# Two transformer layers on one core: a single written-out sequence of positions over blocks of both layers, 64-row maxima, rotation on transposed rows, rows moved by DMA

## The diff under test

The order of all work becomes one list of positions, made ahead of time and written out without loops. Blocks are the outer order and head groups the inner one; layer 0's four blocks come first and layer 1's block 0 last. At a position stand at most one step of maxima, one of exponentials and one V product two positions later, and any number of side jobs: normalising, projecting, rotating, the output projection, the feed-forward part and the weights of one block. The maxima lead by at least 5 positions and not by 20, the probabilities keep 3 steps and not 4. Side jobs share the PSUM banks of the maxima (two pairs) and of the exponentials (three banks) in ring order.

Maxima take 6 terms, 48 rows on each half of 64, from the same tiles that the exponentials read. Steps whose width is at most 256 put two heads of a half in one bank, for one reduction or exponential over both. The rotation acts on projected rows that are already transposed: TensorE projects twice, with weights as they are and with the two of each pair exchanged, VectorE multiplies both by cosine and sine in one instruction, and GpSimd adds them and splits the sum into three bf16 terms. Twelve DMAs for each of Q and K of a block then lay the terms out; the bf16 stacks, their transposes and their stores are gone. GpSimd also takes over most normalising, angles and the weights, beside the causal mask.

```diff
+ORDER = [(0, 0), (0, 1), (0, 2), (0, 3), (1, 1), (1, 2), (1, 3), (1, 0)]
+UNITS = [(l, b, g) for l, b in ORDER for g in range(NG)]
+STEPS = [(n, t) for n, (l, b, g) in enumerate(UNITS) for t in range(TPB * (b + 1))]
-LEAD = 20
-NSLOT = 16
+LEAD = 5
+PRSTEPS = 3
+FIXED = {
+    -1: [("stats", 0, 0), ("angle", 0, 0), ("norm", 0, 0, 0), ("sin", 0, 0), ("xt", 0, 0, 0), ("angle", 0, 1),
+         ("cos", 0, 0), ("q", 0, 0), ("k", 0, 0), ("qs", 0, 0), ("ks", 0, 0), ("v", 0, 0), ("kload", 0, 0),
...
+    18: [("wprep",)],
...
+                waiting.append((p + LAG + 3, "ffn", l, b))
...
+            for p in POSITIONS:
+                e_now, m_now, pv_now = E_AT.get(p), M_AT.get(p), PV_AT.get(p)
+                for turn in range(2):
+                    if e_now and (turn == 0 or not exp_merged(*e_now)):
+                        for pair in ((0, 1) if exp_merged(*e_now) else (turn,)):
+                            scores(*e_now, pair)
+                    if m_now and (turn == 0 or not max_merged(*m_now)):
+                        maxima(*m_now, (0, 1) if max_merged(*m_now) else (turn,))
+                    if pv_now:
+                        product(*pv_now, turn)
+                for job in SIDE[p]:
...
+        def split(eng, link, job):
...
+            link(eng.tensor_tensor(t[:, 0, :], t[:, 0, :], t[:, 1, :], ALU.add))
+            eng.tensor_copy(s[:, 0, :], t[:, 0, :]).then_inc(terms[kind], 1)
+            eng.wait_ge(terms[kind], 3 * no + 1)
+            link(eng.tensor_tensor(t[:, 1, :], t[:, 0, :], s[:, 0, :], ALU.subtract))
+            eng.tensor_copy(s[:, 1, :], t[:, 1, :]).then_inc(terms[kind], 1)
+            eng.wait_ge(terms[kind], 3 * no + 2)
+            eng.tensor_tensor(s[:, 2, :], t[:, 1, :], s[:, 1, :], ALU.subtract).then_inc(terms[kind], 1)
...
+            def load_rows(kind, dst, which, term_of, done):
...
+                            for e in range(2):
+                                at = HALF * e + DH * n
+                                sp.dma_start(dst[at:at + DH, :, :], SPL[kind][HALF * e:HALF * (e + 1), term, :])\
+                                  .then_inc(done, 16)
...
+                    for e in range(2):
+                        rows = slice(HALF * e, HALF * e + MROW)
+                        last = pe.matmul(PS[:, bank + e, at:at + w], Q[rows, b, 2 * g + pair, P * q:P * (q + 1)],
+                                         k[rows, 2 * g + pair, 0:w], start=True, stop=(c < b))
...
+                for n in range(2):
+                    last = pe.matmul(PS[:, bank + n, :], WQK[:, l, (0, 2)[kind == "k"] + n, :], XNT[:, :],
+                                     start=True, stop=True)
...
+                dve.tensor_tensor(T12[split][:, :, :], PS[:, bank:bank + 2, :], CS[:, b, :, :], ALU.mult)\
+                   .then_inc(m_read, 1)
```

More of the change, by code:

```diff
@@ L34 @@
 NB = T // BLK
-TPU = 2
-NU = NT // TPU
 HG = 4
 NG = H // HG
-ROWS = 64
-MROW = 48
-VW = 32
+NP = H // 2
+HALF = 64
+PARTS = 6
+MROW = PARTS * DH
+VC = DH + 1
+VW = 168
 HID0, HID1 = 512, 384
@@ new lines, with max_step, exp_step, max_merged @@
+STEPS = [(n, t) for n, (l, b, g) in enumerate(UNITS) for t in range(TPB * (b + 1))]
+LEAD = 5
+LAG = 2
+PRSTEPS = 3
+GATES = 1
+def max_step(n, t):
+    b = UNITS[n][1]
+    c, q = divmod(t, TPB)
+    return c, q, (BLK if c < b else P * (q + 1))
+def exp_step(n, t):
+    b = UNITS[n][1]
+    return t, P * max(0, t - TPB * b)
+def max_merged(n, t):
+    return max_step(n, t)[2] <= BLK // 2 and max_step(n, t)[0] == UNITS[n][1]
+def exp_merged(n, t):
+    return BLK - exp_step(n, t)[1] <= BLK // 2
@@ new lines, with plan @@
+E_REST = {54}
+FIRST_PREP1, FIRST_FFN = 60, 28
+E_JOBS = {"xt": 1, "v": 1, "at": 1, "maxt": 1, "turn": 1}
+M_JOBS = {"q": 1, "k": 1, "out": 1, "proj": 1, "down": 1}
+def plan():
+    side = defaultdict(list)
+    for p, jobs in FIXED.items():
+        side[p] += jobs
+    m_at, e_at, pv_at, rest = {}, {}, {}, set(E_REST)
+    m_end, e_end = {}, {}
+    free = 26
+    late_k = False
+    waiting = []
+    p = mi = ei = 0
+    last = len(STEPS)
+    while ei < last or waiting or p < max(side):
+        if mi < last:
+            m_at[p] = STEPS[mi]
+            n, t = STEPS[mi]
+            mi += 1
+            if t == TPB * (UNITS[n][1] + 1) - 1:
+                m_end[n] = p
+                side[p].append(("msplit", n))
+                side[p + 1].append(("maxt", n))
+        if ei < last and p not in rest:
+            n, t = STEPS[ei]
+            if n in m_end and p >= m_end[n] + LEAD:
+                e_at[p] = STEPS[ei]
+                pv_at[p + LAG] = STEPS[ei]
+                ei += 1
+                if t == TPB * (UNITS[n][1] + 1) - 1:
+                    l, b, g = UNITS[n]
+                    side[p + LAG].append(("keep", n))
+                    side[p + LAG + 1].append(("out", n))
+                    if g == NG - 1:
+                        e_end[l, b] = p
+                        side[p + LAG + 2].append(("at", l, b))
+                        side[p + LAG + 3].append(("proj", l, b))
+                        waiting.append((p + LAG + 3, "ffn", l, b))
+                        if (l, b) == (0, 3) and late_k:
+                            side[p + 1].append(("kload", 1, 2))
+        for todo in list(waiting):
+            at, what, l, b = todo
+            if at > p or free > p or p < (FIRST_FFN if what == "ffn" else FIRST_PREP1):
+                continue
+            if what == "prep" and b == 3 and (0, 3) not in e_end:
+                continue
+            waiting.remove(todo)
+            if what == "ffn":
+                side[p].append(("norm", l, b, 1))
+                side[p + 3].append(("xt", l, b, 1))
+                side[p + 4].append(("up", l, b, 0))
+                side[p + 5].append(("up", l, b, 1))
+                rest |= {p + 4, p + 5}
+                side[p + 7].append(("down", l, b))
+                if l == 0:
+                    waiting.append((p + 8, "prep", 1, b))
+                free = p + 6
+            else:
+                side[p].append(("norm", l, b, 0))
+                side[p + 3].append(("xt", l, b, 0))
+                side[p + 4] += [("q", l, b), ("qs", l, b), ("qload", l, b)]
+                side[p + 6] += [("k", l, b), ("ks", l, b)]
+                if b != 2 or (0, 3) in e_end:
+                    side[p + 6].append(("kload", l, b))
+                else:
+                    late_k = True
+                side[p + 7].append(("v", l, b))
+                free = p + 8
+        p += 1
+    return side, m_at, e_at, pv_at, range(-1, max(max(side), max(pv_at)) + 1)
@@ new lines, with number @@
+SIDE, M_AT, E_AT, PV_AT, POSITIONS = plan()
+JOBS = [job for p in POSITIONS for job in SIDE[p]]
+UNIT_END = {n: TPB * (b + 1) - 1 for n, (l, b, g) in enumerate(UNITS)}
+STEP_NO = {step: i for i, step in enumerate(STEPS)}
+def number(*kinds):
+    return {job: i for i, job in enumerate(j for j in JOBS if j[0] in kinds)}
+NORM_NO, XT_NO, KEEP_NO, AT_NO = number("norm"), number("xt"), number("keep"), number("at")
+PROJ_NO, DOWN_NO, OUT_NO, UP_NO = number("proj"), number("down"), number("out"), number("up")
@@ new lines, with ring_uses @@
+TERM_NO = {"qs": number("qs"), "ks": number("ks")}
+STATS_NO = {job: i for i, job in enumerate(j for j in JOBS if j[0] in ("stats", "proj") or j[:2] == ("down", 0))}
+LAST_NO = {job: i for i, job in enumerate(j for j in DOWN_NO if j[1] == 1)}
+DIAG_NO = {s: i for i, s in enumerate(s for s in STEPS if s[1] >= TPB * UNITS[s[0]][1])}
+def ring_uses():
+    e_use, m_use, e, m = {}, {}, 0, 0
+    for p in POSITIONS:
+        if p in E_AT:
+            e_use[E_AT[p]] = e
+            e += 2 if exp_merged(*E_AT[p]) else HG
+        if p in M_AT:
+            m_use[M_AT[p]] = m
+            m += 1 if max_merged(*M_AT[p]) else 2
+        for job in SIDE[p]:
+            if job[0] in E_JOBS:
+                e_use[job] = e
+                e += E_JOBS[job[0]]
+            if job[0] in M_JOBS:
+                m_use[job] = m
+                m += M_JOBS[job[0]]
+            if job[0] == "up":
+                for c in up_chunks(job):
+                    e_use[job, c] = e
+                    e += 1
+                    if job[1] == 1:
+                        m_use[job, c] = m
+                        m += 1
+    return e_use, m_use
@@ new lines, in up_chunks, with gates_free @@
+def up_chunks(job):
+    nh = (C0, C1)[job[1]]
+    return (0, 1) if job[3] == 0 else range(2, nh)
+E_USE, M_USE = ring_uses()
+BLOCK_END = {(l, b): (n, UNIT_END[n]) for n, (l, b, g) in enumerate(UNITS)}
+AT_BEFORE = {lb: sum(AT_NO[j] < AT_NO[("at",) + lb] for j in AT_NO) for lb in ORDER}
+def gates_free():
+    chunks = [(job, c) for job in UP_NO if job[1] == 1 for c in up_chunks(job)]
+    free, last = {}, {}
+    for job, c in chunks:
+        free[job, c] = last.get(c % GATES)
+        last[c % GATES] = M_USE[job, c] + 1
+    return free
@@ L63, in rope_frequencies, with exps_done, last_m_use, previous @@
+GATE_FREE = gates_free()
```

(145 more changed lines are left out.)

1487 lines of the change are left out of this document (598 added, 889 removed).

## The computation

```python
def attn(x, Wq, Wk, Wv, Wo, theta):            # theta: 2048 x 4 angles, layer 0 scales them per head by exp(log_scale)
    q, k = rotate_pairs(x @ Wq, theta), rotate_pairs(x @ Wk, theta)   # (x1 cos - x2 sin, x1 sin + x2 cos)
    s = einsum('hqd,hkd->hqk', q, k) / sqrt(8)                        # masked above the diagonal
    return (softmax(s) @ (x @ Wv)) @ Wo
x = x + attn0(layernorm(x))
x = x + gelu(layernorm(x) @ bin(w1).T + b1) @ bin(w2).T + b2          # hidden 512, weights mean|w| * sign(w)
x = x + attn1(layernorm(x))
x = x + (silu(n @ Wg.T) * (n @ Wu.T)) @ Wd.T                          # n = layernorm(x), hidden 384, int weights / 127
```

## Baseline

| | before |
|---|---|
| median of three runs | 1133.09 us |
| the profiled execution | 1144.57 us, span 1142.8 us |
| PE busy | 1021.6 us (89%) |
| DVE busy | 850.9 us (74%) |
| ACT busy | 740.9 us (65%) |
| POOL busy | 188.9 us (17%) |
| DMA | 31.12 MB in 36572 packets |
| granted TensorE clock, mean | 0.895 |

### Its profile

How to read it: one execution, slowest core, us unless ns; L and a number is a source line. 1 busy time by engine, 2 the same in 40 slices (tenths; PEclk the granted TensorE clock), 3 DMA queues, 4 the chain that set the end, 5 groups by cost and what they waited for, 6 DMA issues and landing times.

```text
span 1142.8 us, 26910 instructions
## 1 busy us (share of the span) xinstructions
PE 1021.6 (89%) x9253; PEld 405.2 (35%) x9253; DVE 850.9 (74%) x1212; ACT 740.9 (65%) x1539; POOL 188.9 (17%) x424
## 2 busy tenths in 40 slices
PE   1766999999999899998976689999899998999988
PEld 1541233333333233334654323333223332333346
DVE  7789687995898588854578879788756986886153
ACT  2751477785877587775457237787646775878852
POOL 4430101211020102012033210112110201121000
PEclk9875599998999799989998659999958998999989
DMA  3121010200111020000002201021101110100001
GB/s 97 29 57 29 11 27 23 58 21 21 39 38 30 11 58 20 2 2 1 1 1 57 57 1 24 16 58 30 28 5 39 39 30 15 55 21 2 2 1 38
DMA packets 36572, 31.12 MB, mean 27 GB/s; under 512 B 4960, under 2 KB 36320, under 8 KB 36448
## 3 DMA queue, kind: packets, MB, share of 16 engines
q1 hardware_dynamic: 35632, 29.31, 9.7%
q10 hardware_dynamic: 816, 0.08, 0.1%
HBM read 2.76 MB, written 1.05 MB: 3 GB/s over the span
## 4 chain that ended last, share of the span: by engine, by line
PE 74%; DVE 11%; ACT 8%; issue 5%; DMA 1%; ACTq 0%; SPq 0%; POOLq 0%; POOL 0%; DVEq 0%
PE ps L604 27%; PE ps L586 17%; PE ps L558 13%; DVE max_parts L728 6%; ACT work L837 5%; PE ps L562 4%; PE ps L1064 3%; PE ps L1074 2%; PE ps L687 2%; PE ps L671 1%; PE ps L616 1%; PE ps L1016 1%; DVE x_norm L349 1%; ACT q_and_k_all L860 1%; DVE ln_var L328 1%
## 5 line engine op out<-in xcount | busy, mean ns | idle before, releaser
L837 ACT ACTIVATE work<-ps 128x512 f32<-128x512 f32 (+3 forms) x1280 | 606.4, 533 | 281.0 <-PE ps L586 268.0
L728 DVE TENSOR_REDUCE max_parts<-ps 128x2 f32<-128x1024 f32 (+3 forms) x640 | 655.9, 1059 | 154.0 <-PE ps L562 136.3
L604 PE MATMUL ps<-work,v_group 128*32 128x256 f32 (+1 forms) x4864 | 382.5, 389 | 1.3 <-POOL work L946 1.3
L586 PE MATMUL ps<-q_group,k_group 64*128 64x512 bf16 (+3 forms) x1280 | 265.7, 374 | 27.1 <-issue 13.1
L558 PE MATMUL ps<-q_and_k_group_max 32*128 32x512 bf16 (+3 forms) x1280 | 245.4, 382 | 35.6 <-DVE max_parts L728 33.3
L586 PEld LDWEIGHTS ps<-q_group,k_group 64*128 64x128 bf16 x1280 | 72.6, 93 | 275.1 <-ACT work L837 192.5
L946 POOL TENSOR_SCALAR_AFFINE_SELECT work<-work 128x512 f32<-128x512 f32 x128 | 81.8, 639 | 424.3 <-ACT work L837 424.0
L604 PEld LDWEIGHTS ps<-work,v_group 128*32 128x32 f32 x4864 | 98.4, 111 | 117.9 <-issue 90.0
L558 PEld LDWEIGHTS ps<-q_and_k_group_max 32*128 32x128 bf16 x1280 | 60.7, 92 | 180.0 <-DVE max_parts L728 87.0
L562 PE MATMUL ps<-causal_b,ident_b 128*128 128x128 bf16 x512 | 78.1, 238 | 0.0
L687 PE MATMUL ps<-ident_b,work 128*128 128x128 bf16 x512 | 45.0, 268 | 16.4 <-ACT work L903 16.4
(11 more groups left out here) (129 smaller groups left out, 582.9 us busy)
## 6 DMA issues: line engine op xcount, KB each, us to landing
q_and_k_group_max<-q_and_k_all SPq DMA_DIRECT2D x128, 64.0 KB, 2.0
k_group<-q_and_k_all SPq DMA_DIRECT2D x64, 128.0 KB, 2.4
q_group<-q_and_k_all SPq DMA_DIRECT2D x32, 256.0 KB, 2.5
q_group<-neg_max_rows SPq DMA_DIRECT2D x128, 3.0 KB
x_res<-in_L_attn_x SPq DMA_DIRECT2D x4, 256.0 KB, 5.2
out_x<-x_res SPq DMA_DIRECT2D x4, 256.0 KB, 2.3
w_t<-in_L_ffn_w SPq DMA_DIRECT2D x2, 256.0 KB, 5.5
w_qkv_sb<-in_L_attn_w_qkv SPq DMA_DIRECT2D x1, 192.0 KB, 4.6
```

Source lines behind the costliest of these rows:

```text
L586: pe.matmul(PS[:, turning_bank(s, "exp", j), 0:BLK - q0], K2[rows, j, kt * P:(kt + 1) * P], Q2[rows, j // 2, BLK * b + q0:BLK * (b + 1)], ...
L604: last = pe.matmul(PS[VW * j:VW * (j + 1), O_BANK, lo:hi], VG[:, kt, j, :], PR[:, (4 * s + j) % NSLOT, lo - q0:hi - q0], start=(kt == 0 an ...
L728: dve.tensor_reduce(MX[:, c, q, 2 * pair:2 * pair + 2], PS[:, S_BANKS + 2 * pair:S_BANKS + 2 * pair + 2, 0:w], AX.X, ALU.max)\
L837: act.activation(PR[:, e % NSLOT, 0:BLK - q0], PS[:, turning_bank(s, "exp", j), 0:BLK - q0], ACT.Exp, scale=SCALE).then_inc(e_done, 1)
```

## Timing with the edit

Slower: a run takes 2.6% more time than it did.

The kernel with the change took 1163.95 us (median of four runs, 1156.56 to 1165.43); 1065 us with a range of 1010 to 1120 had been forecast. Against the kernel before, measured beside it, the ratio is 1.0259 with a 95% interval from 1.0176 to 1.0342: it is 2.6% slower, where 6% faster was expected.

What follows compares the result with a forecast made beforehand. TensorE was taken to bound the attention stages: 962 us busy, plus start 40, end 25 and idle time 30, gives 1057 us; small GpSimd waits make it 1065 us, with a range of 1010 to 1120 us.

Steps and rivals of the forecast that it cites:

- strongest way to the slower side: Attention: masks queue behind GpSimd's long jobs; 0.3 us lost at each of about 320 positions gives 1155 us; slower chance 0.08.
- likely case: Whole kernel: 1057 us plus small GpSimd waits makes 1065 us; faster by over 1% had chance 0.86.
- small waits: Attention: waits on GpSimd, whose masks stand behind other jobs, raise the forecast from 1057 to 1065 us.
- granted clock: Beginning of attention: the half-clock stretch comes once instead of in both layers, taking off about 20 us.
- 962 us of busy time: TensorE, whole program: 1021.6 us less 45 plus 5 gives 982, and about 20 less for the clock gives 962.
- transposes' 45.0 us: TensorE: the transposes of the stacks go, taking 45.0 us off its busy time.
- projections: TensorE: 24.3 us becomes 32 matmuls of 512 columns at about 0.65 us and 32 small ones, about 29 us.
- start: Before the first scores: load, normalise, project, angles, split and two dozen DMAs, about 40 us that nothing can cover.
- end: Last block's output projection and feed-forward chain, about 25 us.
- idle time in between: TensorE inside the continuous sequence: idle 3% as before, 30 us, with small waits on GpSimd on top.
- steady attention rate: Attention steps: TensorE's work per step stays the same, busy 138.5 of 143 us, so the rate should stay.
- the other gain: Between stages and around attention: TensorE's idle time, 121 us of the span, is what can be won.

## Review

### Why the prediction was wrong

- **The main cause of the slowdown: long side jobs of GpSimd in one piece, in front of the masks and maxima that TensorE waits for.** The rewritten kernel put the sign arithmetic of two weights (17 us at one position) and the angles of layer 1 (four jobs of about 11 us) into GpSimd's in-order queue in the middle of attention, where a product follows its mask by two positions, about 5 us. With the same work on the same engine cut into slices of at most 2.5 us, one per position, the kernel took 1120.5 us instead of 1164.0, a ratio of 0.987 to the kernel before instead of 1.026. Leaving the work out altogether gave 1121.9 us (ratio 0.990), so within the noise its whole cost lay in how it was laid out: in lumps, and at their places, which moved with the slicing. On VectorE, in one piece of about 9 us and four of 4 to 5, it still took 1150.3 us, with a gap of 9.9 us behind the longest; no run sliced it there.

- **The prediction saw this path and gave it 8 us.** It named masks standing behind 5 to 20 us of other work with 5 us of slack as the strongest way to the slower side, at 1155 us, spread evenly over the positions as 0.3 us each. Its likely case took "small waits". The trace after shows 42.9 us in ten waits, one of them 16.8 us. The failed step is to have averaged: by the prediction's own figures a job of 17 us in front of a 5 us slack is an estimated gap of 12 us, to be taken from the list of jobs and positions one by one, and it measured 16.8. The mask is not the only thing that stood behind such a job: with the masks left out the kernel took 1139.2 us, and TensorE waited 14.7 us for split maxima behind the angles and 13.1 us for the weights behind the signs. One engine's queue had several doors.

- **The granted clock was forecast to gain 20 us and did not.** The prediction expected one stretch at half clock instead of two, as the work is continuous. The second stretch held 34.3 us of TensorE's work (650 to 692 us, mean clock 0.51), so its going could give 17 us at most. The mean clock went from 0.895 to 0.882: from 87 to 319 us it was 0.76 (0.87 in the kernel before), in the same place as the gaps. Without lumps and masks it was 0.87 there and 0.914 over the whole run, and TensorE's busy time fell from 975 to 951 us for the same matmuls: 24 of the 60 us that this profile is shorter. These means mix the two levels, 1.2 and 2.4 GHz. With the lumps alone left out the busy time fell by only 2 of 35 us. So gaps can cost more than their length, but by how much differs from run to run: ten runs of that kernel had mean clocks from 0.892 to 0.912, and 1129 to 1113 us with them. The Trainium skill, "TensorE: Matmul & The Clock Gate", in "Part 1: The HAM clock gate", says that the array is throttled by default and that activity releases it. This case's rows agree: from 232 to 319 us the mean clock was 0.71 with TensorE idle for 20 of 87 us, and 0.86 with it idle for 10 us, when the two jobs were left out.

- **TensorE's work came out near in sum, and in part by luck.** 962 us of busy time had been forecast and 975.2 measured. The transposes' 45.0 us went, as said. The projections were put at 29 us and took 46.1 (37.0 for Q and K, 9.1 for V), 17 us more, and the 20 us from the clock did not come. Together these would have made 999 us; what gave 24 us of it back no run took apart. The slip is in reading the row of the feed-forward matmul: it has 32 records with a busy time of 16.2 us, but the program has 16 such matmuls, since an fp32 matmul leaves two records. One costs 1.01 us, not 0.65, and 32 of them 32 us before the clock. A count in a row has to be set against the count in the program before its mean is used as a price.

- **The start was put at 40 us and costs about 62.** In the first 87 us TensorE is idle for 61.6 us. The first maxima wait for 28 transfers of up to 64 KB that lay out rows, which pass at about one per us (first maxima at 50.65 us), and the first exponential, at 86.27 us, waits for two transfers of 4 KB behind 24 more. The prediction named two dozen transfers and gave them no pace of their own. With half of them on a second queue the kernel took 1158.0 us, with the small ones on a second queue 1167.4, neither different from the change itself. The trace shows the rows moving at 66 GB/s with 0.38 of the 16 DMA engines' time in use (23.6 to 50.6 us) and at 61 GB/s with 0.51 (60 to 86 us). The Trainium skill, "DMA: Bandwidth & Descriptors", in "Issuing engines are not separate DMA queues", says that transfers of all issuing engines run on the same 16 DMA engines and that a second issuer only saves issue time; both runs agree (69 GB/s from 23.6 to 47 us with both queues in use, and a first exponential only 0.8 us earlier with the small transfers on their own queue). The same page, in "Why a DMA increments its semaphore by 16 and not by 1", says that a transfer is spread over the largest number of engines up to 16 that divides the outermost size of both sides; here one side has 8 partitions, so it would be 8 engines. Shares of 0.38 and 0.51 do not speak against it, but no run varied it.

- **The sum, term by term:** busy 962 forecast and 975.2 measured; start 40 and 61.6; end 25 and 25.0 (idle time from 1073 us on); idle time in between 38 with the small waits, and 99.2 measured (986 us from 87 to 1073 with TensorE busy for 886.8). These make 1161 us. Slicing takes back 43 us of the 99 us of excess over the forecast. Leaving out the lumps and the masks together takes 58. What is left above the forecast then (a span of 1101.6 us) is the start, 60 us for 40, and idle time in between, 65 us for 38, while the busy time, 951, lies 11 us below it. Those 65 us are waits for maxima, exponentials and GpSimd's splits and normalising, which no run took apart.

- **What held:** the steady attention rate hardly changed with 64-row maxima. TensorE was busy for 114.4 of 116 us from 551 to 667 us; over the whole program the matmuls of the maxima were busy for 260.0 us (245.4 before, so 6% more), those of the exponentials' scores for 264.6 (265.7) and the V products for 375.4 (382.5). The end of the program came out at the forecast 25 us of idle time. What did not come is the other gain, TensorE's idle time between stages: behind 319 us it stood idle for 71 us, before the change for 68.

### What to carry to other kernels

When work is moved onto an engine "with room", list its jobs in queue order and compare each one's length with the slack of the next small thing that the bounding engine needs from that queue; the engine's busy share says nothing on this (GpSimd stood at 30%). A long job is cut into slices shorter than the slack, which here gave as much as removing it. A gap in TensorE can cost more than its length, since the clock can stay low behind it (here between 2 of 35 and 24 of 60 us were busy time). Look for the other things that wait on the same queue before taking away one wait.

### What the runs showed of the hardware that had not been expected

- Transfers that lay out 64 partitions' rows of 1 KB onto 8 partitions passed at about one 64 KB transfer per us (28 in 27 us), at 66 GB/s from one queue and 69 from two. A 4 KB transfer issued behind them, on either queue, was followed by its first use only 10 to 11 us later.
- GpSimd took 1.04 to 1.51 us for 128x512 fp32 operations for which VectorE took 0.43 to 1.01 us in the same job (17 us against about 9 us), in the middle of attention.
- The profile keeps two records of each fp32 matmul: 64 for the 32 projections of Q and K.
